# Graph attention layer with residual norm: the residual h of each unit is added by an accumulating DMA

**Trace summary.** The page is one execution under the profiler, slowest core; times in us unless marked ns, Lnnn a source line. Parts: engine busy times, 40 slices in busy tenths (PEclk is TensorE's granted clock), DMA queues, the critical chain, the costliest instruction groups (busy, mean ns, idle before and its releaser), DMA issues.

```text
span 1477.9 us, 72959 instructions
## 1 busy us (share of the span) xinstructions
PE 1226.1 (83%) x33296; PEld 1184.8 (80%) x33296; DVE 1342.3 (91%) x2158; ACT 1253.1 (85%) x1393; POOL 487.1 (33%) x326
## 2 busy tenths in 40 slices
PE   2499988989799987989889897998879998988840
PEld 2399987889789887988888897988879888878830
DVE  1499999999999999999999999999999899999972
ACT  1699998999889997999979898799969999798900
POOL 1002233343334423343343433244324333433331
PEclk9799999999899998999999999999999999999975
DMA  9415464583755655485745737566554857452324
GB/s 156 75 58 83 69 100 74 109 129 76 104 108 96 133 77 82 94 138 96 112 81 103 116 75 103 106 108 124 87 62 105 129 90 112 79 82 53 74 59 86
DMA packets 113169, 140.50 MB, mean 95 GB/s; under 512 B 6224, under 2 KB 103632, under 8 KB 112848
## 3 DMA queue, kind: packets, MB, share of 16 engines
q0 software_dynamic: 67072, 67.12, 40.4%
q1 hardware_dynamic: 45232, 67.45, 13.7%
q10 hardware_dynamic: 544, 1.05, 0.2%
HBM read 219.09 MB, written 17.17 MB: 160 GB/s over the span
## 4 chain that ended last, share of the span: by engine, by line
PE 34%; DVE 32%; issue 15%; ACT 8%; DMA 5%; POOL 4%; SPq 0%; DVEq 0%; ACTq 0%; POOLq 0%
PE acc L715 29%; ACT s L400 6%; DVE gn L479 6%; DVE gn L484 6%; PE hp L697 5%; DMA att<-scratch_beta 4%; POOL s_head L322 2%; DVE vh L587 2%; DVE v L580 2%; DVE met_adj L492 2%; DVE s_head L551 2%; DVE att L594 2%; DVE bn_row L565 1%; DMA gn<-in_xT 1%; DVE hb L574 1%
## 5 line engine op out<-in xcount | busy, mean ns | idle before, releaser
L715 PEld LDWEIGHTS acc<-vh,gn 128*128 128x128 fp8e4 x32768 | 1100.7, 99 | 195.6 <-issue 177.7
L715 PE MATMUL acc<-vh,gn 128*128 128x65 f16 x32768 | 1116.1, 196 | 165.9 <-issue 121.9
L400 ACT ACTIVATE s<-sbc,lc 128x1024 int8<-128x1024 f32 x1024 | 1084.7, 1143 | 22.0 <-DVE gn L479 21.4
L479 DVE TENSOR_TENSOR gn<-s,m 128x2048 uint16<-128x2048 uint16 x256 | 311.4, 1216 | 11.5 <-ACT s L400 11.5
L484 DVE TENSOR_TENSOR gn<-gn,m 128x2048 uint16<-128x2048 uint16 x256 | 312.3, 1220 | 2.4
L316 POOL TENSOR_SCALAR m_head<-s_head 128x8 f32<-128x8 f32 x64 | 13.3, 207 | 831.5 <-DVE s_head L542 831.5
L322 POOL TENSOR_SCALAR s_head<-s_head 128x8 f32<-128x8 f32 x64 | 180.4, 2818 | 26.5 <-DVE s_head L551 26.5
L325 POOL TENSOR_TENSOR r_head<-s_head,exponent 128x8 f32<-128x8 f32 x64 | 145.2, 2269 | 5.3
L697 PE MATMUL hp<-wa,xT 128*128 128x264 f32 x448 | 127.6, 408 | 0.6 <-ACT hs L367 0.3
L367 ACT ACTIVATE hs<-hp 128x264 f32<-128x264 f32 x128 | 49.6, 387 | 71.0 <-PE hp L697 70.6
L580 DVE TENSOR_TENSOR v<-hb,er 128x520 f32<-128x520 f32 x128 | 84.0, 698 | 8.5
(11 more groups left out here) (53 smaller groups left out, 581.6 us busy)
## 6 DMA issues: line engine op xcount, KB each, us to landing
m<-in_adjT POOLq DMA_DIRECT2D x64, 512.0 KB, 13.4
sbc<-scratch_rows SPq DMA_DIRECT2D x64, 512.0 KB, 5.3
att<-in_x POOLq DMA_DIRECT2D x16, 1024.0 KB, 9.8
att<-scratch_beta POOLq DMA_DIRECT2D x16, 1024.0 KB, 9.7
out<-att SPq DMA_DIRECT2D x16, 1024.0 KB, 5.1
xT<-in_xT SPq DMA_DIRECT2D x56, 256.0 KB, 3.1
gn<-in_xT ACTq DMA_DIRECT2D x2, 512.0 KB, 5.2
gn<-in_xT SPq DMA_DIRECT2D x2, 512.0 KB, 22.1
```

What stands on the lines that cost most here:

```text
L400: ins = act.activation(s8[:, n % S_SLOTS, j, :], sbc[:, k % SBC_SLOTS, :], ACT.Sign, bias=nd, scale=-1.0)
L479: dve.tensor_tensor(u16(gn[:, n % GN_SLOTS, 0, :, :]), u16(s8[:, n % S_SLOTS, :, :]), u16(mask_of(n)), ALU.bitwise_and).then_inc(and_made, 1)
L715: ins = pe.matmul(out[:, f * E1:(f + 1) * E1], mask, vh[:, h, j, f, part, :], start=(j == 0 and it % 3 == 0 and f == 0 and part == 0), sto ...
```

**Old kernel.**

| | before |
|---|---|
| time, median of 3 | 1480.04 us (1478.04 to 1483.3) |
| profiled execution: time, span | 1479.69 us, 1477.9 us |
| PE busy | 1226.1 us (83%) |
| DVE busy | 1342.3 us (91%) |
| ACT busy | 1253.1 us (85%) |
| POOL busy | 487.1 us (33%) |
| mean granted TensorE clock | 0.944 |
| software DMA queue (q0) | 67072 packets, 67.12 MB, 40.4% |
| hardware DMA queue (q1) | 45232 packets, 67.45 MB, 13.7% |

**Computes.**

```python
# B, N, D = 8, 2048, 256;  H, E = 4, 64;  adj is 0 or 1, about 1.6% ones
h = einsum('bnd,hde->bhne', x, W)
e_src = einsum('bhne,hte->bhtn', h, a_src); e_dst = einsum('bhne,hte->bhtn', h, a_dst)
weight = leaky_relu(mask * (e_src[:, :, 0, :, None] + e_dst[:, :, 0, None, :]), 0.01)
weight = where(adj == 0, -1e9, weight)
dst = einsum('bhij,bhje->bhie', softmax(weight), h) + bias
out = relu(dst) + h                       # the residual that the change is about
out = (out - mean_e(out)) / sqrt(var_e(out) + 1e-6) * gamma + beta    # per head, over e
y = layernorm(x + out)                    # over all 256 columns of a row
```

**Patch.** The add of h moves from VectorE (`dve.tensor_tensor` from `hs` in SBUF) to a DMA issued by GpSimd, which adds from DRAM into `att`. For this each half-batch's h is stored to the DRAM tensor `scratch_heads` after its projection. `att` has three half-batch buffers in place of two. `head_sums` is at quad 3 in place of 1 of unit k+2, `centre` at quad 0 of k+3 in place of quad 2 of k+2, `squares` and `square_sums` at quad 2 of k+3, `normalise` and `gain` at quad 0 of k+4, and the stages of the half-batch 3 or 4 quads later. The mask loads are issued at quad 2 in place of 0. The evacuation of the projected tiles (`copy_h`) is one quad later, and waits for the store of h where it waited for the add.

```diff
--- before.py
+++ after.py
@@ -65,6 +65,7 @@
     xT_d = io["xT"].rearrange("(k p) n -> p k n", p=P)
     adjT_d = io["adjT"].rearrange("b (c t p) (q i) -> b q c p t i", p=P, t=JQ, q=2)
     rows_d = io["rows"]
+    h_t = io["heads"].rearrange("(r t p) d -> p r t d", p=P, t=IT)
 
     with ExitStack() as ctx:
         def sb(name, shape, dt=F32):
@@ -98,7 +99,7 @@
         v32 = sb("v32", [P, IT, 2, E1])
         u_sb = sb("u_sb", [P, IT, E1])
         rden = sb("rden", [P, U, IT])
-        att = sb("att", [P, 2, IT, D])
+        att = sb("att", [P, 3, IT, D])
         sq = sb("sq", [P, IT, E])
         scrap_h = sb("scrap_h", [P, 4 * D], BF16)
         s_head = sb("s_head", [P, 2, IT])
@@ -159,7 +160,8 @@
         beta_in = sem("beta_in")
         x_added = [sem(f"x_added{i}") for i in range(2)]
         beta_added = [sem(f"beta_added{i}") for i in range(2)]
-        o_made = sem("o_made")
+        h_stored = [sem(f"h_stored{i}") for i in range(2)]
+        h_added = [sem(f"h_added{i}") for i in range(2)]
         s1_made = sem("s1_made")
         mean_made = sem("mean_made")
         cent_made = sem("cent_made")
@@ -172,7 +174,7 @@
         row_stats = sem("row_stats")
         r2_made = sem("r2_made")
         fin_made = sem("fin_made")
-        out_stored = [sem(f"out_stored{i}") for i in range(2)]
+        out_stored = [sem(f"out_stored{i}") for i in range(3)]
         met_done = sem("met_done")
         viol_step = sem("viol_step")
         viol_step_dve = sem("viol_step_dve")
@@ -180,7 +182,7 @@
 
         block = ctx.enter_context(nc.Block())
 
-        TAIL = 22
+        TAIL = 28
         V_FIRST, V_STEP = 23, 3
         ACT_SIGNS = 4
 
@@ -197,8 +199,8 @@
             return ap.unsqueeze(1).to_broadcast([P, IT, E])
 
         def att_of(k):
-            b, q, h = unit(k)
-            return att[:, q, :, h * E:(h + 1) * E]
+            r, h = k // H, k % H
+            return att[:, r % 3, :, h * E:(h + 1) * E]
 
         def head_of(tile, h):
             return tile[:, h * E:(h + 1) * E]
@@ -247,9 +249,14 @@
                 src = rows_d[r, h * IT:(h + 1) * IT, :].rearrange("t i -> (t i)").partition_broadcast(P)
                 sp.dma_start(sbc[:, slot, :], src).then_inc(sbc_in[slot], 16)
 
+            def store_h(r):
+                sp.wait_ge(hs_copied, r * IT + IT)
+                b, q = r // 2, r % 2
+                sp.dma_start(h_t[:, r, :, :], hs[:, b % 2, q * IT:(q + 1) * IT, 0:D]).then_inc(h_stored[q], 16)
+
             def store_out(r):
                 sp.wait_ge(fin_made, r + 1)
-                sp.dma_start(out_t[:, r, :, :], att[:, r % 2, :, :]).then_inc(out_stored[r % 2], 16)
+                sp.dma_start(out_t[:, r, :, :], att[:, r % 3, :, :]).then_inc(out_stored[r % 3], 16)
 
             for first in (u_made,):
                 sp.sem_inc(first, FIRST)
@@ -275,6 +282,8 @@
             load_s(0)
             load_s(1)
             store_rows(1)
+            store_h(0)
+            store_h(1)
             for n in range(NQ + TAIL):
                 k, c = n // 4, n % 4
                 b, m = n // QB, n % QB
@@ -284,12 +293,14 @@
                     load_x((b + 1) * 8 + m // 2 + 1)
                 if b + 2 < B and m in (14, 16):
                     load_x((b + 2) * 8 + m // 2 - 7)
-                if b + 1 < B and m in (20, 28):
-                    store_rows((b + 1) * 2 + (m == 28))
-                if n % 16 == 5 and n >= 37:
-                    store_out((n - 37) // 16)
-            sp.wait_ge(out_stored[0], B * 16)
-            sp.wait_ge(out_stored[1], B * 16)
+                if b + 1 < B and m in (21, 29):
+                    store_rows((b + 1) * 2 + (m == 29))
+                if b + 1 < B and m in (16, 24):
+                    store_h((b + 1) * 2 + (m == 24))
+                if n % 16 == 9 and n >= 41:
+                    store_out((n - 41) // 16)
+            for i in range(3):
+                sp.wait_ge(out_stored[i], len(range(i, 2 * B, 3)) * 16)
 
         @block.gpsimd
         def _(pool):
@@ -299,16 +310,23 @@
                     pool.wait_ge(m_checked, 4 * (r - 2) + c + 1)
                 pool.dma_start(m8[:, r % 2, c * JQ:(c + 1) * JQ, :], adjT_d[r // 2, r % 2, c]).then_inc(m_in[r % 2][c], 16)
 
+            def add_h(k):
+                r, h = k // H, k % H
+                pool.wait_ge(att_made, k + 1)
+                pool.wait_ge(h_stored[r % 2], (r // 2 + 1) * 16)
+                pool.dma_start(att_of(k), h_t[:, r, :, h * E:(h + 1) * E], accum_op=ALU.add)\
+                    .then_inc(h_added[k % 2], 16)
+
             def add_x(r):
                 pool.wait_ge(norm_step, 4 * r + 4)
-                pool.dma_start(att[:, r % 2, :, :], x_t[:, r, :, :], accum_op=ALU.add).then_inc(x_added[r % 2], 16)
+                pool.dma_start(att[:, r % 3, :, :], x_t[:, r, :, :], accum_op=ALU.add).then_inc(x_added[r % 2], 16)
 
             def add_beta(r):
                 pool.wait_ge(x_added[r % 2], (r // 2 + 1) * 16)
                 if r == 0:
                     pool.wait_ge(beta_in, 16)
                 src = io["beta_rows"].unsqueeze(1).to_broadcast([P, IT, D])
-                pool.dma_start(att[:, r % 2, :, :], src, accum_op=ALU.add).then_inc(beta_added[r % 2], 16)
+                pool.dma_start(att[:, r % 3, :, :], src, accum_op=ALU.add).then_inc(beta_added[r % 2], 16)
 
             def head_mean(k):
                 pool.wait_ge(s1_made, k + 1)
@@ -337,18 +355,20 @@
             pool.wait_ge(consts_set, 3)
             for n in range(NQ + TAIL):
                 k, c = n // 4, n % 4
-                if c == 0 and k + 4 < U:
+                if c == 2 and k + 4 < U:
                     load_mask(k // H + 1, k % H)
-                if c == 1 and 0 <= k - 2 < U:
+                if c == 0 and 0 <= k - 2 < U:
+                    add_h(k - 2)
+                if c == 3 and 0 <= k - 2 < U:
                     head_mean(k - 2)
-                if c == 1 and 0 <= k - 3 < U:
+                if c == 2 and 0 <= k - 3 < U:
                     head_scale(k - 3)
-                if n % 16 == 11 and n >= 27:
-                    add_x((n - 27) // 16)
-                if n % 16 == 14 and n >= 30:
-                    add_beta((n - 30) // 16)
-                if n % 16 == 1 and n >= 33:
-                    row_scale((n - 33) // 16)
+                if n % 16 == 12 and n >= 28:
+                    add_x((n - 28) // 16)
+                if n % 16 == 0 and n >= 32:
+                    add_beta((n - 32) // 16)
+                if n % 16 == 5 and n >= 37:
+                    row_scale((n - 37) // 16)
             pool.wait_ge(met_done, 1)
             pool.partition_all_reduce(broken_all[:], broken[:, 6:7], P, RMAX).then_inc(viol_step, 1)
             pool.wait_ge(viol_step, 1)
@@ -362,7 +382,7 @@
                 act.wait_ge(hp_made, t + 1)
                 if b >= 2:
                     act.wait_ge(hb_made, (b - 1) * 8)
-                    act.wait_ge(o_made, (b - 2) * UB + (H if m < IT else UB))
+                    act.wait_ge(h_stored[m // IT], (b - 1) * 16)
                     act.wait_ge(lc_made, (b - 1) * 2)
                 act.activation(hs[:, b % 2, m, :], hp[:, t % 2, 0:HL], ACT.Copy).then_inc(hs_copied, 1)
 
@@ -431,16 +451,16 @@
                 b, m = n // QB, n % QB
                 if n < NQ:
                     signs(n)
-                if c == 0 and 0 <= k - 3 < U:
+                if c == 2 and 0 <= k - 3 < U:
                     squares(k - 3)
                 high = builds_ago(n, 2, 3)
                 if high:
                     high_values(*high)
                 if b + 1 < B:
-                    if 4 <= m < 20:
-                        copy_h((b + 1) * JT + m - 4)
-                    if m in (9, 13, 17, 21):
-                        square_h((b + 1) * 4 + (m - 9) // 4)
+                    if 5 <= m < 21:
+                        copy_h((b + 1) * JT + m - 5)
+                    if m in (10, 14, 18, 22):
+                        square_h((b + 1) * 4 + (m - 10) // 4)
                     if m in (16, 24):
                         exponentials((b + 1) * 2 + (m == 24))
 
@@ -525,19 +545,13 @@
             def attend(k):
                 r, h = k // H, k % H
                 dve.wait_ge(rden_made, k + 1)
-                if h == 0 and r >= 2:
-                    dve.wait_ge(out_stored[r % 2], (r // 2) * 16)
+                if h == 0 and r >= 3:
+                    dve.wait_ge(out_stored[r % 3], (r // 3) * 16)
                 dve.scalar_tensor_tensor(out=att_of(k), in0=u_sb[:, :, 0:E], scalar=0.0, in1=over_e(rden[:, k, :]),
                                          op0=ALU.max, op1=ALU.mult).then_inc(att_made, 1)
 
-            def add_h(k):
-                b, q, h = unit(k)
-                dve.wait_ge(att_made, k + 1)
-                src = hs[:, b % 2, q * IT:(q + 1) * IT, h * E:(h + 1) * E]
-                dve.tensor_tensor(att_of(k), att_of(k), src, ALU.add).then_inc(o_made, 1)
-
             def head_sums(k):
```

(36 more changed lines are left out.)

**Estimate beforehand.** The prediction took VectorE as the limit, with ScalarE about 3 to 5% behind. It summed 1480 - 29 (VectorE's add removed, a third given back) + 9 (tail) = 1460 us, range 1440 to 1492.

**Effect.** The edit cost 3.0% of the run time.

| | before | after |
|---|---|---|
| median | 1480.64 us (4 runs) | 1521.81 us (1520.09 to 1526.21, 4 runs) |
| ratio, 95% interval | | 1.0295 (1.0273 to 1.0317) |
| profiled execution: time, span | 1479.69, 1477.9 us | 1523.21, 1521.3 us |

The account below looks back on a forecast made before the run.

Parts of the forecast that it names:

- VectorE is the limit, 64 x 0.678 = 43 us come off, two thirds of them gained: Main loop: VectorE limits; dropping its 0.678 us add of h 64 times removes 43 us, of which 29 us are gained.
- TensorE has 12 to 18 us to spare in each 150: Mid-kernel: TensorE has 12 to 18 us to spare in each 150 us stretch, so VectorE is taken as the limit.
- In the loop the latency of the DMA hides: In the loop: VectorE reads the sum about 16 us after the attend, so the adding DMA's latency should mostly hide.
- the x add: A DMA of 1024 packets of 1 KB, landing in 10.4 us; the h add was bounded at half to all of that.
- The tail grows by about 9 us: Last unit: nothing hides the DMA of h, so its issue plus landing adds about 9 us.
- Strongest way to the other side: the DMA engines fill up, VectorE waits for h, 1560 us: Every unit: DMA engines need 23.0 us and become the limit, head sums wait for h; about 1560 us; chance of slower 0.21.
- 81 to 105%: In the loop: total use of the DMA engines' time with the new DMA, making some stalls likely behind a mask load.

**Why the prediction was wrong.**

**Main cause.** TensorE's instructions come from memory by DMA, in 276 packets of 16.4 KB, about one for each quad. The change stores h (16 times 1 MB) and adds it back (64 DMAs of 256 KB), which raised the mid-kernel share of the two data queues from 57.6 to 72.3%. The code packets then start later, and TensorE stands still in the middle of a quad whose data are long ready: 133.8 us in place of 100.4 us. With the turns from batch to batch and one at a projection of the next batch's h, all its standstills are 178.2 us in place of 122.8 us. That the traffic is the cause is shown by two runs: the kernel before with this traffic alone, sent to a tile that nobody reads, took 1522.83 us (ratio 1.0290), as the changed kernel with 1521.81 us (1.0295); the changed kernel without the traffic took 1482.60 us (1.0014). That it acts through late code packets is read from the traces, as no run changed the code's supply by itself: 95 in 100 standstills end 1.2 to 1.9 us after the end of a code packet, and from 300 to 1250 us the DMA engines' packets in the 2 us ahead of such a packet summed to about 96% of their time before and 115% after (packets overlap), ahead of the other code packets to about 36% and 46%. The rival that the traffic holds up TensorE's data falls, as the waits for data went down, from 22.3 to 3.9 us. The Trainium skill, "Runtime: NRT & Kernel Launch", section "Instruction fetch mechanics", has each engine's sequencer fetch its code by a DMA queue in blocks of 16 KiB, 256 instructions; the 16.4 KB per packet agree. It calls the cost of crossing a block mostly hidden; here the trace disagrees, with 100.4 us inside quads already before. The skill's "DMA: Bandwidth & Descriptors", section "Queues, rings and completion order", says that a DMA engine serves its queues in turn, a packet at a time, which would make a code packet wait behind data; no run here shows the turns themselves.

**"VectorE is the limit, 64 x 0.678 = 43 us come off, two thirds of them gained."** This step failed. VectorE's busy time did fall by 35.5 us, but with the add left out and nothing else changed the kernel took 1480.26 us against 1482.80 us. A VectorE at 96% of its time was not what TensorE waited for: the XOR of a quad ended 6.3 to 10.0 us ahead of its matmuls on average in the third to seventh batch, and no wait for data fell there; the 22.3 us of them were in the first, second and last batch. In the changed kernel the lead was 11.8 to 13.5 us, and VectorE waited 91.8 us for TensorE. VectorE is the other limit, just behind: with the masks loaded for the first batch only, standstills fell by 69 us, waits for data rose by 79 us, and the time stayed at 1488.68 us against 1484.04 us.

**"TensorE has 12 to 18 us to spare in each 150."** Misread. Most of that idle time was no reserve. From 600 to 950 us of the kernel before the waits and the row of TensorE's matmuls say so:

```profile
PE acc L715 <- issue: 35.2, 24, 3.3
L715 PE MATMUL acc<-vh,gn 128*128 128x65 f16 x8276 | 285.3, 197 | 39.1 <-issue 35.2 <-DVE gn L484 3.8
```

Of 39.1 us of idle time 35.2 us were ended by no semaphore, and only 3.8 us by VectorE; and these stood at the turn to the fifth batch, up to 746.5 us, where the quad's XOR had ended at 738.1 us. The busy share was taken for the answer instead.

**"In the loop the latency of the DMA hides."** Right. VectorE waited for the landing of h only 10.8 us in all, 9.1 us of them in the last two units, and it landed in 7.1 us (median over the span), within the bounds of half to all of the 10.4 us of the x add.

**"The tail grows by about 9 us."** Right in kind, too large: from the last matmul to the end it is 57.3 us before and 62.4 us after, 5.1 us more.

**"Strongest way to the other side: the DMA engines fill up, VectorE waits for h, 1560 us."** The side was right and the mechanism wrong, so it is luck that it names the right side. The data queues stood at 72% in mid-kernel and not at 81 to 105%: the landing of the x add had been taken for the time that it keeps the engines. A unit's add of h keeps the 16 engines for 2.9 us (1024 packets of 46 ns) and not for 5.2 to 10.4 us; a 1 KB packet took 102 ns in an add and 172 ns in a mask load (medians). Before the last batch VectorE never waited for h. The harm was done on a queue with 1.2% of the engines' time.

**The sum of the 43.4 us between the two spans.** Standstills inside quads +33.4 us, at the six turns from batch to batch +16.4 us (22.1 to 38.5), at a projection in the first batch +4.6 us, waits at the heads of quads -17.4 us, an earlier first quad -1.5 us, busy TensorE +2.4 us, tail +5.1 us; together 43.0 us. The turns and the projection follow the later order and not the traffic: 33.3 and 4.8 us in the changed kernel without its DMAs of h, 21.5 and 0.6 us in the kernel before with the spare traffic. At the turns TensorE's loop goes back to the start of the code of a batch, and TensorE starts again 1.8 to 2.2 us after the end of a code packet in all eight kernels; why that packet comes later with the later order is open. Without the traffic these parts are made up elsewhere: the profiled run had 90.0 us of standstills inside quads (100.4 us before), 15.0 us of waits for data (22.3 us), and TensorE was busy for 9.3 us less. That run took 1474.31 us, the fastest of its kernel, so a part of this is the spread between runs. The clock explains little of the changed kernel's loss: it stood at the lower level for 122 us in place of 96 us, but TensorE's busy time rose by 2.4 us only.

**What to carry to other kernels.**

A long stretch of TensorE code written out in full is itself a DMA customer: if a program issues a matmul and a weight load every 30 ns or so, ask for the waits of TensorE that end in "issue", compare them with the packets of the instruction queue, and count a new DMA as a possible delay to them, also where nobody waits for it. Before moving work off the busiest engine onto DMAs, leave that work out once: if the time stays, the engine was only one of two limits. Where two limits stand at the same height, a change pays only if it lowers one without touching the other.

**What the runs showed of the hardware.**

- Standstills of TensorE end 1.2 to 1.9 us after the end of a code packet of 16.4 KB (95 in 100 before and after), whose own duration hardly varies (medians 0.96 to 0.99 us in all kernels timed here).
- Accumulating DMAs with 1024 packets of 256 B landed in 7.1 us, those with 1024 of 1 KB in 11.5 to 12.5 us in the same kernel (medians). A packet took 46 ns and 102 ns.
- The loss went rather with the time that the DMAs keep the engines than with the number of their packets: the same bytes in a quarter of the packets, 55% of the packets' time, kept about 60% of the loss of the adds, with wide intervals.
